# A language-model block on one core: gathered values summed by accumulating transposes, waits between the batches by pair of heads, and the embedding and the merged table moved to the start

## The chip, the cores and the metric

One core of a Trainium2 chip runs the whole program as one launch. The metric is the device time of one execution in microseconds (us). The kernel before was timed three times, and one more execution was profiled; all rows below are of that one.

## The reference, cut to what matters

There are 2 batches of 2048 tokens. Every token gets an embedding of 64 numbers, then an attention, then a product-key layer that is itself followed by a causal attention:

```python
# embedding: rows of three tables, chosen by the token's id
fourier = a_n[token_ids] * cos(ang) + b_n[token_ids] * sin(ang)
base = einsum('bsf,df->bsd', fourier, proj_w) + proj_b
h = einsum('bsd,bsde->bse', base, rule_transform[token_rules[token_ids]])
# first attention: 8 heads, causal, of the normalized h
h = h + attn(layernorm(h))
# product keys: for each token and head the 16 best of 4096 rows, with softmax weights
kv_scores, ind = pk(x)                      # x = layernorm(h)
k = einsum('bnhk,bnhkd->bnhd', kv_scores, keys_table[ind])
v = einsum('bnhk,bnhkd->bnhd', kv_scores, values_table[ind])
# second attention, causal, 8 heads, with these k and v
h = h + (softmax(mask(einsum('bihd,bjhd->bhij', q, k))) @ v) @ Wo
```

## The kernel before, in words

**Tiles.** A tile is 128 tokens, numbered u = 0 to 31; tiles 0 to 15 are the first batch, 16 to 31 the second. Tile u attends to the tiles of its own batch up to itself, so its two attentions (att 1 and 2) cost `blocks(u)` = 1 to 16 blocks of keys for each pair of heads. There are 4 pairs. A group g is four tiles; the embedding is made by groups.

**The steps of one tile.** Embedding by group: GpSimd gathers three table rows for each token (lines 667 to 669, step `em`), VectorE and ScalarE make angles, sines and the Fourier sum (`ea`, `eb`, `ec`), TensorE projects it, and 50 masked products (`rd` on VectorE, `re` on TensorE) apply the rules, whose matrices SP loads in pieces of five (`rules`, line 637). First attention: scores (line 850), their move with mask and minimum (line 1160), exponentials (line 715), transposes of the weights (line 860), the copy (line 721), products with the values (line 873) and the sum (lines 1169 to 1181). Then `q0`, `q1`, `q2` and the choice of the 16 best rows for each head (`c`, 22 steps on VectorE), the weights, and the list of rows for each head (`row`, line 1233).

**Two kinds of heads.** For heads 0 to 5 (NG = 6) GpSimd gathers the chosen rows of `kv_table`, a table in DRAM with a key and its value side by side: 16 gathers of 128 rows for each tile and head, half a head to a slot, four slots (line 681). ScalarE multiplies each by its weight (line 779). TensorE sums the 16 with an identity as the stationary operand (line 950, step `gb`). ScalarE copies the value half to `v2` and the key half to `k_rows` (step `gc`, through `store_kv`, lines 692 to 699); a transpose (line 991) and a copy (line 811) then give `k2T`, which the second attention's scores read. For heads 6 and 7 the whole table is read in 32 chunks (`tab`, `db`, `dc`, `dd`).

**Between the batches.** `k2T` and `v2` have room for one batch. Before a tile of the second batch writes there, `store_kv` waits until the last product with the values of tile 15, pair 3, is done (line 694), for every head.

**What sets the order.** A planner at the head of the program gives each step an engine, a length, a place, needs, and the buffers that it takes and gives. `arrange` runs it as a list: an engine that is free begins, of the steps that are ready and whose buffers are free, the one with the lowest place. The result is a fixed program order for TensorE, ScalarE, VectorE, GpSimd and SP; on the chip each engine runs its own order, with semaphores between them. First attention has place u - 2, second attention u + LATER with LATER = 1.3 (lines 85, 114, 122), the choice u - 1, the gathers their running number, and the embedding's gathers a place between the gathers of earlier tiles.

**The set-up.** A block ahead of all this loads the weights and multiplies them together. In it ScalarE issues the merge of the two tables into `kv_table`, 8 MB each (lines 553 and 554), before it copies the transposed weights. No engine goes on to the main block before the set-up of all engines is done. The first gather and the first table chunk wait for both merge transfers.

```python
# line 667, one of the three gathers of a tile's embedding
pool.indirect_dma_start(e_a[:, e, j, :], None, a_n, at).then_inc(s_emb[e], 16)
# line 694, ahead of each write to v2 and k_rows
if u >= T:
    act.wait_ge(s_pv, no["PE", "pv", 2, T - 1, LAST, halves(T - 1) - 1])
# line 950, step gb
last = nc.tensor.matmul(dst[:, 0:2 * D], ident[:], G[:, n % SLOTS, r % HALF, :],
                        start=r == 0, stop=r == TOPK - 1)
```

## Time and profile before

| | us |
|---|---|
| median of 3 runs | 4747.58 |
| lowest, highest | 4742.51, 4747.68 |
| the profiled execution | 4745.09 |
| its span, first to last instruction | 4743.3 |
| TensorE (PE) busy | 4231.9 |
| VectorE (DVE) busy | 3318.4 |
| GpSimd (POOL) busy | 3168.3 |
| ScalarE (ACT) busy | 2804.1 |

An engine that is busy all the time is not always the one that sets the end, and one that issues transfers is not counted as busy between them. "Issue" in the column of releasers is time in which an engine waited for nothing that the profile shows. The granted clock is a share of TensorE's full speed: 1.00 is 2.4 GHz, 0.50 is 1.2 GHz. PEld is TensorE's load of stationary operands, which overlaps its products. Matmul ends are modelled, so durations of neighbours overlap.

### The profile page before, as it was taken

The page shows a single profiled execution, that of the slowest core. Times are in us where ns is not written, and L with a number is a line of the kernel's source. Part 1 is how long each engine was busy: PE and PEld are TensorE (multiplying, and loading weights), DVE is VectorE, ACT ScalarE, POOL GpSimd, SP SyncE. Part 2 cuts the span into 40 slices and gives each one's busy share as a digit, 9 for nine tenths or more (in the row PEclk, how much of TensorE's full clock was granted, in tenths as well). Part 3 has the DMA queues.
Part 4 walks back from the last instruction along what each step waited for, and adds up shares of the span by engine and source line. Part 5 has one row for each costly group of instructions (what it writes and reads, how often), then busy time and mean ns, then how long its engine had stood idle before and what let it go on. Part 6 is the DMA issues. An engine that isn't in the chain of part 4 may idle for free.

```text
span 4743.3 us, 97484 instructions
## 1 busy us (share of the span) xinstructions
PE 4231.9 (89%) x33353; PEld 3024.1 (64%) x33353; DVE 3318.4 (70%) x13584; ACT 2804.1 (59%) x7546; POOL 3168.3 (67%) x3189
## 2 busy tenths in 40 slices
PE   3577998998999999998998989899988989899898
PEld 1355666666676666666655666666666666666676
DVE  3788877777776777567778678877777674656633
ACT  1345665556666666675655556666666666576565
POOL 3277777777777777764730777777777777766471
PEclk9788999999999999999999999999999999999999
DMA  7033333333223333222321233333333332222231
GB/s 176 20 80 85 85 87 85 80 90 84 80 77 88 84 81 82 81 76 57 86 63 30 81 86 85 89 82 86 85 86 84 82 83 82 79 77 73 62 84 30
DMA packets 511504, 376.20 MB, mean 79 GB/s; under 512 B 198436, under 2 KB 460708, under 8 KB 511012
## 3 DMA queue, kind: packets, MB, share of 16 engines
q0 software_dynamic: 101376, 203.64, 16.5%
q1 hardware_dynamic: 344068, 149.53, 11.3%
q10 hardware_dynamic: 65568, 16.78, 1.6%
q8 instruction: 271, 4.44, 0.4%
q14 instruction: 221, 1.81, 0.1%
HBM read 368.62 MB, written 17.83 MB: 81 GB/s over the span
## 4 chain that ended last, share of the span: by engine, by line
PE 39%; DVE 9%; ACT 6%; issue 2%; POOL 1%; DMA 1%; DVEq 0%; ACTq 0%; POOLq 0%
PE bank L950 8%; PE bank L873 7%; PE bank L850 6%; PE bank L860 6%; PE bank L980 5%; PE bank L969 3%; ACT SS L715 3%; DVE SS L1160 2%; ACT G L779 2%; PE bank L913 1%; POOL G L681 1%; PE bank L970 1%; DVE ranks L1253 1%; DVE pks L1251 1%; DVE E L1269 1%
## 5 line engine op out<-in xcount | busy, mean ns | idle before, releaser
L681 POOL DMA_INDIRECT G<-kv_table,row_u x3072 | 3064.6, 998 | 1367.0 <-issue 890.3
L779 ACT ACTIVATE G<-G,weight 128x128 f32<-128x128 f32 x3072 | 970.5, 394 | 59.1 <-DMA G<-kv_table,row_u 59.1
L721 ACT COPY PT<-bank 128x512 f32<-128x512 f32 (+1 forms) x1152 | 635.2, 559 | 452.7 <-PE bank L860 442.9
L1269 DVE SCALAR_TENSOR_TENSOR E<-bank,E 128x256 f32<-128x256 f32 x1024 | 425.4, 422 | 665.8 <-ACT E L800 647.2
L950 PE MATMUL bank<-G,ident 128*128 128x128 f32 x6144 | 764.8, 286 | 44.9 <-ACT G L779 25.8
L950 PEld LDWEIGHTS bank<-G,ident 128*128 128x128 f32 x6144 | 736.4, 200 | 89.3 <-ACT G L779 50.4
L860 PE MATMUL bank<-ident,SS 128*128 128x128 f32 x4352 | 697.8, 283 | 59.8 <-ACT SS L715 20.8
L980 PE MATMUL bank<-tab,E 128*128 128x128 f32 x4096 | 691.3, 293 | 26.5 <-DVE E L1269 18.3
L980 PEld LDWEIGHTS bank<-tab,E 128*128 128x128 f32 x4096 | 549.1, 195 | 229.2 <-issue 214.1
L715 ACT ACTIVATE SS<-SS,least 128x128 f32<-128x128 f32 (+15 forms) x512 | 610.8, 1196 | 96.8 <-DVE least L1160 96.0
L860 PEld LDWEIGHTS bank<-ident,SS 128*128 128x128 f32 x4352 | 496.7, 143 | 249.3 <-issue 119.8
L800 ACT ACTIVATE E<-bank 128x256 f32<-128x256 f32 x1024 | 386.6, 380 | 428.7 <-PE bank L970 420.6
L1160 DVE CUSTOM_DVE_ANT_0 SS<-bank,causal,least 128x512 f32<-128x512 f32 (+3 forms) x768 | 468.6, 648 | 220.8 <-PE bank L850 202.3
L969 PE MATMUL bank<-dT,sel 128*128 128x256 bf16 x3072 | 517.3, 279 | 56.7 <-DVE E L1269 27.6
L1160 DVE CUSTOM_DVE_ANT_0 SS<-bank,causal 128x512 f32<-128x512 f32 (+3 forms) x512 | 306.9, 637 | 156.9 <-PE bank L850 153.5
L969 PEld LDWEIGHTS bank<-dT,sel 128*128 128x128 bf16 x3072 | 262.1, 99 | 228.1 <-issue 102.0
L850 PE MATMUL bank<-k2T,q 64*128 64x512 f32 (+3 forms) x1280 | 334.4, 597 | 66.6 <-DVE least L1160 65.8
L873 PE MATMUL bank<-PT,v 128*64 128x128 f32 x4352 | 368.7, 289 | 14.7 <-ACT PT L721 14.1
L873 PE MATMUL bank<-PT,x 128*64 128x128 f32 x4352 | 363.4, 287 | 14.1 <-ACT PT L721 13.3
L850 PE MATMUL bank<-x1T,q 64*128 64x512 f32 (+3 forms) x1280 | 327.5, 584 | 44.3 <-DVE least L1160 42.1
L696 ACT COPY v<-bank 128x64 f32<-128x64 f32 x192 | 40.2, 209 | 504.8 <-PE bank L950 504.8
L873 PEld LDWEIGHTS bank<-PT,v 128*64 128x64 f32 x4352 | 230.5, 138 | 134.6 <-issue 78.7
(187 smaller groups left out, 4896.2 us busy)
## 6 DMA issues: line engine op xcount, KB each, us to landing
tab<-kv_table SPq DMA_DIRECT2D x1024, 128.0 KB
G<-kv_table,row_u POOLq DMA_INDIRECT x3072
rule_buf<-in_L_tok_rule_transform SPq DMA_DIRECT2D x160, 80.0 KB
kv_table<-in_L_ffn_keys_table ACTq DMA_DIRECT2D x1, 8192.0 KB, 31.9
kv_table<-in_L_ffn_values_table ACTq DMA_DIRECT2D x1, 8192.0 KB, 62.2
out_rows<-obuf SPq DMA_DIRECT2D x32, 32.0 KB
e_a<-in_L_tok_a_n,ids POOLq DMA_INDIRECT x32, 2.8
e_b<-in_L_tok_b_n,ids POOLq DMA_INDIRECT x32, 2.7
```

The costliest lines, as they stand in the source:

```text
L681: pool.indirect_dma_start(G[:, n % SLOTS, r, :], None, kv_table, bass.IndirectOffsetOnAxis(ap=row_u[:, u % RING, c:c + 1], axis=0),).then_ ...
L715: nc.scalar.activation(p, p, ACT.Exp, bias=least[:, at, e, chunks(g[1]) - 1:chunks(g[1])], scale=-1.0, accum_out=sums[:, at, e:e + 1]).the ...
L721: nc.scalar.copy(PT[:, slot["pt", *g, j], 0:width], X[slot["tr", *g, j]][:, 0:width]).then_inc(s_xa, 1)
L779: last = nc.scalar.mul(G[:, n % SLOTS, r, :], G[:, n % SLOTS, r, :], weight[:, u % RING, h, at:at + 1])
L850: last = nc.tensor.matmul(XS[e][:, 0:n], q, keys, start=True, stop=True)
L860: last = nc.tensor.transpose(dst[:, (2 * i + e) * P:(2 * i + e + 1) * P], SS[:, at:at + P], ident[:])
L873: last = nc.tensor.matmul(Z[e * D:(e + 1) * D, 0:P], v, PT[:, at, (2 * i + e) * P:(2 * i + e + 1) * P], start=t == 0, stop=t == blocks(u) - 1)
L950: last = nc.tensor.matmul(dst[:, 0:2 * D], ident[:], G[:, n % SLOTS, r % HALF, :], start=r == 0, stop=r == TOPK - 1)
L969: nc.tensor.matmul(dst[:, 0:W], sel[:, c, :], dT[:, part, :], start=part == 1, stop=part == 3)
L980: last = nc.tensor.matmul(ACC[:, cols], E[:, n % NE, cols], tab[:, n % TAB_SLOTS, d, :], start=c == 0 and d == 0, stop=c == CHUNKS - 1, sk ...
L1160: V.tensor_tensor_reduce(SS[:, at:at + n * P], XS[e][:, 0:n * P], add, -1.0, least[:, k, e, c - 1:c] if c else -LOWEST, ALU.add, ALU.min, ...
L1269: V.scalar_tensor_tensor(e, X[slot["db", u, c]][:, W:2 * W], 0.0, e, ALU.max, ALU.min).then_inc(s_xv, 1)
```

## The change

- **Products (`gb`).** The gathered block G is now the stationary operand and the identity moves, in transpose mode, and the 16 add up in PSUM: the result is already transposed, keys and values on partitions. The tables' halves are swapped for odd heads (1, 3, 5), so that a pair's keys land where `k2T` wants them. `gc` copies the key half straight to `k2T` and the value half to `vT`; the step `k` transposes the values of a pair back and copies them to `v2`. For heads 6 and 7 it stays as it was.
- **Waits between the batches.** The write to `k2T` waits for the last score of tile 15 of the same pair, the write to `v2` for the last product with the values of the same pair. The scores of the second attention need `gc` of their two heads, the products with the values need `k`.
- **Embedding.** The gathers of group 0 are issued in the set-up, behind the ids; those of groups 1 to 7 come first in GpSimd's main order. Groups 2 to 7 go to the upper end of SS, from there to DRAM (`keep`), and back to SBUF when due (`back`). VectorE's first score there waits once for all six stores.
- **The table.** It is merged in 16 transfers of one head and one table, 1 MB each: one in the set-up, 15 as steps of ScalarE that the planner sets 4.2 us apart. No wait stands between them.
- **Order.** LATER is 1.8; the first tile's choice has place -4; `divide_ids` runs in VectorE's set-up; the planner's lengths of `gb` and `gc` are 1.8 and 0.33 instead of 3.55 and 0.26.

```diff
-    LATER = 1.3
+    LATER = 1.8
+    SOONER = 0.0
+    LATE = 14
+    FIRST = -4.0
...
+    emb_kept = nc.dram_tensor("emb_kept", [GROUPS, P, GT, 2 * D + 1], F32, kind="Internal").ap()
...
                     if att == 2:
-                        needs.append(("ACT", "k", u, p))
+                        needs += [("ACT", "gc", u, 2 * p), ("ACT", "gc", u, 2 * p + 1)] if 2 * p < NG else [("ACT", "k", u, p)]
...
-        at = u - 1.0
+        at = u - 1.0 if u else FIRST
...
             if u >= T:
-                needs.append(("DVE", "y", 2, T - 1, LAST))
-            step(("PE", "gb", u, h), 3.55, u + (h + 1) / NG, needs, [("X", ("gb", u, h))],
+                needs.append(("PE", "s", 2, T - 1, h // 2, chunks(T - 1) - 1))
+            step(("PE", "gb", u, h), 1.8, u + (h + 1) / NG, needs, [("X", ("gb", u, h))],
...
-        place = max(0, (g - 1) * GT - 1) * 2 * NG - 0.5 - (10 if g < 2 else 0)
-        step(("POOL", "em", g), 15.0, place, [("POOL", "em", g - 1)] if g else [], [("EMB", ("emb", g))], [], 2.0)
+        if g:
+            step(("POOL", "em", g), 15.0, g - 100.0, [], [("EMB", ("emb", g))] if g < 2 else [], [], 2.0)
+        if g >= 2:
+            step(("SP", "keep", g), 0.1, g - 100.0, [("POOL", "em", g)], [], [], 3.0)
+            step(("SP", "back", g), 0.1, at - 2.0, [("SP", "keep", n) for n in range(2, GROUPS)], [("EMB", ("emb", g))], [], 3.0)
...
+    for n in range(1, 2 * H):
+        step(("ACT", "table", n), 0.2, n - 100.0, [("ACT", "table", n - 1)] if n > 1 else [], [], [], 4.0)
...
+        def merge_table(act, n):
+            which, h = merges[n]
+            at = 1 - which if h in swapped else which
+            rows = slice(h * HROWS, (h + 1) * HROWS)
+            act.dma_start(kv_table[rows, at * D:(at + 1) * D], (keys_table, values_table)[which][rows, :]).then_inc(s_table, 16)
+
+        staged = lambda g: SS[:, NSS * BANK - (GROUPS - g) * GT * (2 * D + 1):][:, 0:GT * (2 * D + 1)].rearrange("p (t f) -> p t f", f=2 * D + 1)
+        def embedding(pool, g):
+            dst = emb[:, g, :, :] if g < 2 else staged(g)
+            for j in range(GT):
...
+                pool.indirect_dma_start(dst[:, j, 0:D], None, a_n, at).then_inc(s_emb[g], 16)
...
@@ set-up, GpSimd @@
+                pool.wait_ge(s_ids, 32)
+                embedding(pool, 0)
@@ set-up, ScalarE @@
-                act.dma_start(kv_table[:, 0:D], keys_table).then_inc(s_table, 16)
-                act.dma_start(kv_table[:, D:2 * D], values_table).then_inc(s_table, 16)
+                merge_table(act, 0)
@@ SP @@
+                    elif what == "keep":
+                        g, = args
+                        sp.wait_ge(s_emb[g], 16 * 3 * GT)
+                        sp.dma_start(emb_kept[g], staged(g)).then_inc(s_kept, 16)
+                    elif what == "back":
+                        g, = args
+                        sp.wait_ge(s_kept, 16 * (GROUPS - 2))
+                        sp.wait_ge(s_x, no["PE", "ra", g - 2])
+                        sp.dma_start(emb[:, g % 2, :, :], emb_kept[g]).then_inc(s_back[g % 2], 16)
@@ ScalarE, gc @@
-                        store_kv(u, h, X[slot["gb", u, h]][:, 0:2 * D], None).then_inc(s_xa, 1)
+                        pair, src = h // 2, X[slot["gb", u, h]]
+                        if u >= T:
+                            act.wait_ge(s_score, no["PE", "s", 2, T - 1, pair, chunks(T - 1) - 1])
+                        of_k, of_v = (slice(e * D, (e + 1) * D) for e in (h % 2, 1 - h % 2))
+                        nc.scalar.copy(k2T[of_k, pair, u % T * P:(u % T + 1) * P], src[of_k, 0:P])
+                        nc.scalar.copy(vT[of_v, pair, :], src[of_v, 0:P]).then_inc(s_xa, 1)
@@ ScalarE, k @@
+                            if u >= T:
+                                act.wait_ge(s_pv, no["PE", "pv", 2, T - 1, pair, halves(T - 1) - 1])
+                            nc.scalar.copy(v2[:, u % T, 2 * pair:2 * pair + 2, :],
+                                           src[:, 0:P].rearrange("p (h f) -> p h f", f=D)).then_inc(s_xa, 1)
@@ TensorE, gb and k @@
-                            last = nc.tensor.matmul(dst[:, 0:2 * D], ident[:], G[:, n % SLOTS, r % HALF, :],
-                                                    start=r == 0, stop=r == TOPK - 1)
+                            last = nc.tensor.matmul(dst[:, 0:P], G[:, n % SLOTS, r % HALF, :], ident[:],
+                                                    start=r == 0, stop=r == TOPK - 1, is_transpose=True)
-                        nc.tensor.transpose(dst[:, 0:P], k_rows[:, pair * P:(pair + 1) * P], ident[:]).then_inc(s_x, 1)
+                        nc.tensor.transpose(dst[:, 0:P], vT[:, pair, :] if 2 * pair < NG else k_rows[:], ident[:]).then_inc(s_x, 1)
@@ VectorE, scores @@
+                        if not kept and scores_at(g, 1) + u % T * P + P > NSS * BANK - (GROUPS - 2) * GT * (2 * D + 1):
+                            dve.wait_ge(s_kept, 16 * (GROUPS - 2))
+                            kept = True
```

## Rows read from the trace of the kernel before

**Rows 1.** The page: busy time by engine, and GpSimd's in 40 slices.

```profile
PE 4231.9 (89%) x33353; PEld 3024.1 (64%) x33353; DVE 3318.4 (70%) x13584; ACT 2804.1 (59%) x7546; POOL 3168.3 (67%) x3189
...
POOL 3277777777777777764730777777777777766471
```

**Rows 2.** Groups (busy us, mean ns | idle before), then waits (us, times, longest).

```profile
L681 POOL DMA_INDIRECT G<-kv_table,row_u x3072 | 3064.6, 998 | 1367.0 <-issue 890.3 <-PE bank L950 362.4 <-DVE row_u L1233 55.7
...
L950 PEld LDWEIGHTS bank<-G,ident 128*128 128x128 f32 x6144 | 736.4, 200 | 89.3 <-ACT G L779 50.4 <-issue 37.6
...
L860 PEld LDWEIGHTS bank<-ident,SS 128*128 128x128 f32 x4352 | 496.7, 143 | 249.3 <-issue 119.8 <-ACT PT L721 46.0 <-ACT SS L715 41.1
...
POOL G L681 <- issue: 890.3, 2902, 1.9
...
POOL G L681 <- PE bank L950: 362.4, 76, 187.1
```

**Rows 3.** GpSimd's timeline: start, duration, and [idle time before] of five gathers.

```profile
210.54 1.68 POOL L681 DMA_INDIRECT G<-kv_table,row_u  x1 [54.50 <-DVE row_u L1233]
...
2169.35 0.94 POOL L681 DMA_INDIRECT G<-kv_table,row_u  x1 [44.00 <-PE bank L950]
...
2199.22 0.94 POOL L681 DMA_INDIRECT G<-kv_table,row_u  x1 [10.19 <-PE bank L950]
...
2614.92 0.94 POOL L681 DMA_INDIRECT G<-kv_table,row_u  x1 [187.07 <-PE bank L950]
...
4448.38 0.94 POOL L681 DMA_INDIRECT G<-kv_table,row_u  x1 [41.90 <-PE bank L950]
```

**Rows 4.** Windows of line 681, then 667: GpSimd busy (count), clock, DMA.

```profile
0.00:2430.00 2430.00, 1569.69 (x1568) 0.95 0.32 83
...
210.50:2430.00 2219.50, 16.82 (x16) 0.96 0.30 81
```

**Rows 5.** Windows: busy PE, PEld, DVE, ACT, POOL; clock, DMA share, GB/s.

```profile
210.50:500.00 289.50, 217.57 (x1457) 158.29 (x1459) 245.48 (x1061) 131.73 (x412) 223.93 (x216) 0.83 0.30 78
...
2425.00:2615.00 190.00, 166.47 (x1262) 106.72 (x1263) 157.32 (x730) 97.11 (x205) 2.32 (x4) 0.96 0.13 36
...
4652.00:4743.30 91.30, 79.77 (x665) 53.17 (x663) 29.81 (x88) 48.00 (x94) 0.27 (x1) 0.97 0.05 14
...
500.00:4652.00 4152.00, 3830.40 (x30603) 2758.89 (x30602) 2925.69 (x11961) 2579.61 (x6914) 2890.39 (x2905) 0.98 0.29 80
```

**Rows 6.** Timelines of ScalarE and VectorE up to the first embedding.

```profile
12.60 29.24 ACTq L554 DMA_DIRECT2D kv_table<-in_L_ffn_values_table  x1
...
56.43 1.28 ACT L730 ACT_TABLE_LOAD   x1 [0.52 <-PEq L490]
...
75.22 0.43 DVE L1041 TENSOR_TENSOR e_a<-e_a,masked 128x256 f32<-128x256 f32 x1 [12.74 <-DMA rule_i<-in_L_tok_token_rules,ids]
```

**Rows 7.** VectorE's largest group between 157 and 210.5 us.

```profile
L1197 DVE SCALAR_TENSOR_TENSOR masked<-rule_row,base 128x512 f32<-128x512 f32 x14 | 9.6, 689 | 2.7 <-PE bank L913 2.4
```

**Rows 8.** GpSimd's timeline: one of the embedding's gathers.

```profile
102.99 1.14 POOL L668 DMA_INDIRECT e_b<-in_L_tok_b_n,ids  x1 [0.30 <-issue]
```

**Rows 9.** Line 667: its transfers' time from issue to landing.

```profile
DMA to landing us min/median/max: 2.4/2.8/5.8
```

**Rows 10.** TensorE's timeline: products, four transposes, one transpose.

```profile
2033.55 3.84 PE L950 MATMUL bank<-G,ident 128*128 128x128 f32 x32
...
2039.47 0.60 PE L860 MATMUL bank<-ident,SS 128*128 128x128 f32 x4
...
2048.78 0.27 PE L991 MATMUL bank<-ident,k_rows 128*128 128x128 f32 x1
```

**Rows 11.** Windows of line 950: PE busy, PEld busy, clock, DMA.

```profile
500.00:4652.00 4152.00, 702.29 (x5716) 676.22 (x5717) 0.98 0.29 80
```

**Rows 12.** ScalarE's groups of two copies that change.

```profile
L696 ACT COPY v<-bank 128x64 f32<-128x64 f32 x192 | 40.2, 209 | 504.8 <-PE bank L950 504.8
...
L811 ACT COPY k2T<-bank 128x128 f32<-128x128 f32 x128 | 34.0, 266 | 20.7 <-PE bank L991 19.5 <-issue 0.9
```

157 lines of the change are left out of this document (89 added, 68 removed).

## The prediction

> **What bounds the kernel now.** I read the page first: TensorE busy 89% of the span, GpSimd 67% [rows 1]. GpSimd's share misleads. One gather takes 998 ns, 3072 of them 3064.6 us, and 890.3 us more lie in 2902 gaps called issue, 0.307 us each [rows 2]: GpSimd cannot start the next one sooner. So a gather costs 1.305 us, and all of them 4007 us of the 4743.3. The line of 40 slices shows it: GpSimd stands at 7 nearly everywhere, which is its full rate, but for a slow start, a hole in slices 18 to 22 and an uneven end [rows 1].
>
> The waits of GpSimd price the rest: 362.4 us until the products of line 950, which empty the gather slots, and 187.1 us of it in one wait [rows 2]. The timeline places them: 44.00 and 10.19 us near 2170 and 2199, 187.07 us up to 2614.92, 41.90 us up to 4448.38 [rows 3]. The first three, 241 us, are the border between the two batches: by 2430 us 1568 gathers are done [rows 4], 32 more than a batch has, which is as many as the four slots hold. There `store_kv` (line 692) waits for the last read of the first batch's values.
>
> The windows say who is late: from 500 to 4652 us TensorE is busy 3830.4 of 4152 us, 92.3%, at a granted clock of 0.98 [rows 5]. In the border's hole it is 166.47 of 190 us busy: it works off the second attention that it owes. So two limits lie close together, the issue of gathers and TensorE's program order, and both have to be eased.
>
> **The change, part by part.** *The account of GpSimd before*: first gather at 210.54 [rows 3]; 4007 us of gathers; 48 embedding gathers among them (16 of line 667 in that stretch, and as many of lines 668 and 669) [rows 4], at 1.05 us (16.82 by 16) and 0.30 us of gap each, so 64 us; 91 us from the end of the gathers to the end of the span [rows 5]. That leaves 371 us of stalls, 241 at the border and 130 elsewhere.
>
> *First gather.* ScalarE's second merge transfer holds its queue for 29.24 us in the set-up [rows 6]. With one part of 16 there, that goes: copies and products of the weights follow the transposes at once, and the set-up ends near 29 instead of 56.4 us, minus 27. VectorE then waited 12.74 us for the first embedding rows, up to 75.22 [rows 6]. They are now asked for when the ids have landed and are there; the ids' division moves into the set-up too. Together minus 41 us up to the first attention. Behind it, between 157 and 210.5 us, VectorE also did other tiles' work, 9.6 us of it rule masks [rows 7]; with their scores, sums and normalizing I count 18 us (an estimate: twice that row, less 1). Place -4 sets tile 0's choice before it: minus 18, bounds 0 and 25. That gives 151 us. The other claim on that moment is GpSimd's: 84 embedding gathers now stand ahead of it, at 1.24 us (0.94, as most gathers take [rows 3], and 0.30) or 1.44 us (1.14 and 0.30 [rows 8]): 104 to 121 us, from 29 to 133 or 150 us. Both claims meet at 151. Upwards: rule pieces now load while the merge runs; the slowest embedding row took 5.8 us to land [rows 9], a piece lasts five masks of 0.69 us [rows 7] or, with their gaps, about 3.7 us, and ten late pieces would cost 20 us; the stores of embeddings on SP's queue wait for GpSimd and hold the rule loads behind them, some 5 us twice. I take 151, between 136 and 180.
>
> *Embedding out of the gathers' stretch*: minus 64 us, for the waits of the 48 go with them. Six stores and six loads of 264 KB take their place (129 words by 4 tiles by 128 partitions); the DMA engines stand at a share of 0.29 [rows 5]. The wait of VectorE for the stores comes once; only scores in the upper part of SS need it, and these begin with the longer rows.
>
> *The products.* Before, 16 float32 products are 32 passes: 3.84 us. Four transposes of the scores take 0.60 us, one transpose of the same shape 0.27 [rows 10], so one more costs 0.11 us and 16 take 1.92: half. Of the 702.3 us of line 950 between 500 and 4652 us [rows 11], 351 go (bounds: nothing, and the rival with open loads). Their loads are now of G, but the scores' transposes load their data too, at 143 ns against 200 [rows 2], and the price of loads that don't overlap is a rival below. ScalarE's two copies of some 209 ns become two of 64 partitions by 128, nearest to the 266 ns of the k copies [rows 12]: plus 22 us in 192 pairs, on an engine busy 59% [rows 1], so nothing.
>
> *Two limits after.* TensorE: 3830 less 351 is 3479 us, at 92.3% a stretch of 3770 instead of 4152; with the start 59 us earlier the span would be 4743 - 59 - 382 = 4302. GpSimd: 151 + 4007 + stalls + tail. At the border the wait is now by pair: `gb` of the new batch's first two heads needs only the last score of pair 0, not the sum of pair 3. I leave 50 us of the 241 (bounds 0 and 180), since second attention still runs late there, and LATER 1.8 instead of 1.3 sets it further back in the order. Of the 130 elsewhere, which come where TensorE is full, I leave 60 (0 to 130). The tail: 86 of 91 us (60 to 110). The added waits of ScalarE on scores hold its copies behind them, but TensorE's order has already passed that score when it makes the product. Sum: 151 + 4007 + 110 + 86 = 4354. The later limit counts. The profiled run stood at 4745.1, 1.8 above its span, the median 2.5 above that; I say 4354.
>
> **A rule against it.** The trace shows TensorE at a mean granted clock of 0.83, a mix of its two levels of 1.2 and 2.4 GHz, where it was busy 217.57 of 289.5 us, and at 0.98 where it was 92.3% busy [rows 5]; the forecast's 3479 us in a stretch of 4152 - 330 = 3822 is 91%, so by the rows the clock stays near 0.98. The Trainium skill (TensorE: Matmul & The Clock Gate, Part 4: PE-mode transpose) says that transposes do not count as work that keeps the full clock; by that rule the mix with 3072 more of them would lose clock, and the span would be that of the rival called clock, some 4504 us. The trace neither bears this out nor excludes it: in the border's hole, with hardly a product, the clock was 0.96 at 88% busy [rows 5].
>
> **The rivals.**
> - *No stalls left.* Both limits are easy and the gathers run through: 151 + 4007 + 0 to 20 + 75 = 4245. For it: GpSimd ran without stalls for long stretches. Against: TensorE would have to be 94% busy. 0.14.
> - *The border stays.* TensorE's order still owes tile 15's second attention when slot 4 is full; pair 0's last score then comes perhaps 120 us before the whole tile's end and the hole shrinks to some 150 us instead of 50: 4454. For it: TensorE was behind throughout [rows 5], and LATER grows. 0.18.
> - *The start does not come earlier.* The merge in parts, the rules and the 84 gathers are in each other's way, and the first gather stays at 200 or so: 4354 + 50 = 4405. 0.08.
> - *Clock.* TensorE falls from 0.98 to 0.93 by its thinner work: 3479 us becomes 3666, the stretch 3972, the span 4743 - 59 - 180 = 4504. 0.07.
> - *Slower: loads in the open.* Each accumulating transpose waits for its own load of G: 16 times 0.200 and 0.27 us is 7.5 us in place of 3.84 [rows 2, 10], plus 660 us of TensorE time over some 180 products in the stretch (5716 passes by 32 [rows 11]), a stretch of 4865 and a span near 5400. The point from which this decides: with the start's 59 us given back, TensorE may grow by 54 us, 0.30 us for each product, so over 4.14 us a product the change is slower. Against: the scores' transposes, with loads of the same size, follow each other at 0.11 us. 0.03.
>
> **How the numbers follow.** The forecast, 4354 with its own range of 4290 to 4420, has 0.50. The range 4225 to 4490 takes in the first three rivals and leaves out the clock and the open loads, and the edges of the others. Faster 0.95: all but the open loads and a clock that falls to 0.88 or lower, where TensorE's stretch is as long as before. 0.2% (9.5 us) is about what a measurement of this kernel can tell from no change; within it 0.01; slower 0.04.
>
> **What would show it.** The first gather at 136 to 180 us; no embedding gather between row gathers; the set-up's end near 29 us; 3072 passes on the product's line where there were 6144, groups of 16 in some 1.9 us; GpSimd's waits for that line down from 362 to about 100 us, the longest below 60; TensorE 89 to 92% busy in the long stretch at 0.97 of the clock. I am wrong if one wait at the border is over 100 us, if the clock falls under 0.93 between 500 us and the end, or if row gathers cost more than 1.32 us each.

## The result, and the profile after

The changed kernel takes 4589.76 us (median of 4 runs, 4588.63 to 4592.68), the kernel before 4747.63 beside it: a ratio of 0.967, 95% interval 0.965 to 0.969. The forecast was 4354 us with a range of 4225 to 4490. So the direction was right, but only 158 of the 394 us came. The profiled execution took 4588.7 us, 1.9 above its span.

The page, as [rows 1] before:

```profile
PE 3964.2 (86%) x30281; PEld 2715.4 (59%) x30281; DVE 3308.1 (72%) x13584; ACT 2847.8 (62%) x7546; POOL 3152.4 (69%) x3189
...
POOL 7477777777777677654744777777677777777670
```

TensorE lost 268 us of busy time: the product's line lost 353 (764.8 to 411.5 us), and all other lines together grew by 86. GpSimd's line starts earlier, its end is fuller, but the hole in the middle is still there. The groups and waits, as [rows 2]:

```profile
L748 POOL DMA_INDIRECT G<-kv_table,row_u x3072 | 3051.6, 993 | 1287.4 <-issue 892.1 <-PE bank L1031 159.8 <-PE bank L939 112.1
...
L1031 PE MATMUL bank<-ident,G 128*128 128x128 f32 x3072 | 411.5, 292 | 58.8 <-DVE E L1337 35.6 <-ACT G L839 8.5 <-ACT PT L779 5.9
...
L1031 PEld LDWEIGHTS bank<-ident,G 128*128 128x128 f32 x3072 | 372.5, 151 | 107.8 <-issue 76.8 <-ACT G L839 29.9
...
POOL G L748 <- PE bank L1031: 159.8, 52, 93.8
...
POOL G L748 <- PE bank L939: 112.1, 63, 26.5
```

TensorE's timeline has one product, as in [rows 10]:

```profile
1520.99 1.97 PE L1031 MATMUL bank<-ident,G 128*128 128x128 f32 x16
```

The product has half its passes, 16 in 1.97 us where 32 took 3.84, and each loads in 151 ns, nearer to the 143 of the scores' transposes than to the old 200 [rows 2]. GpSimd waits less for the product (159.8 us against 362.4), but now 112.1 us for line 939, the transposes of the scores. Its timeline, as [rows 3]:

```profile
181.86 1.68 POOL L748 DMA_INDIRECT G<-kv_table,row_u  x1 [41.45 <-DVE row_u L1301]
...
2000.78 0.94 POOL L748 DMA_INDIRECT G<-kv_table,row_u  x1 [26.46 <-PE bank L939]
...
2171.64 0.94 POOL L748 DMA_INDIRECT G<-kv_table,row_u  x1 [24.98 <-PE bank L961]
...
2450.96 0.94 POOL L748 DMA_INDIRECT G<-kv_table,row_u  x1 [93.81 <-PE bank L1031]
```

The border's long wait is 93.81 us instead of 187.07, and smaller ones stand ahead of it, behind whatever TensorE had in its order just then. The windows (busy PE, PEld, DVE, ACT, POOL; clock, DMA share, GB/s), as [rows 5]:

```profile
470.00:4479.40 4009.40, 3560.42 (x27543) 2453.38 (x27542) 2912.53 (x11996) 2608.11 (x6873) 2829.02 (x2857) 0.95 0.30 81
...
4479.40:4586.80 107.40, 88.83 (x706) 53.85 (x706) 32.71 (x101) 57.19 (x103) 0.00 (x0) 0.95 0.01 2
```

From 470 us to the last gather TensorE is busy 3560.42 of 4009.4 us, 88.8% at a clock of 0.95, where it was 92.3% at 0.98 before. The forecast's account, term by term (a gather is 993 ns and a gap of 892.1 / 2888 = 0.309 us, so 1.302):

| us | before | forecast | after |
|---|---|---|---|
| first gather | 210.5 | 151 | 181.9 |
| 3072 gathers | 4007 | 4007 | 4000 |
| embedding gathers among them | 64 | 0 | 0 |
| stalls of GpSimd | 371 | 110 | 298 |
| end of gathers to end | 91 | 86 | 107 |

Of the 233 us missed, 188 are stalls, 31 the first gather, 21 the tail. The stalls are what has to be explained.

At the start, the timelines of ScalarE and VectorE, as [rows 6]:

```profile
30.05 4.27 ACTq L517 DMA_DIRECT2D kv_table<-in_L_ffn_keys_table  x1
34.35 1.28 ACT L790 ACT_TABLE_LOAD   x1 [5.38 <-issue]
...
36.31 0.42 DVE L1106 TENSOR_TENSOR emb<-emb,masked 128x256 f32<-128x256 f32 x1 [3.06 <-ACT masked L790]
...
56.06 0.69 DVE L1265 SCALAR_TENSOR_TENSOR masked<-rule_row,base 128x512 f32<-128x512 f32 x1 [2.79 <-PE bank L994]
```

The embeddings are there in time, but the third merge part holds ScalarE's queue for 4.27 us ahead of the sine, and the rules then wait in pieces. The first attention's first scores begin at 104.62 us on TensorE, where they began at 133.69.

### The profile page after: what moved, and what is told of

It reads as the page before. It is cut to its first block, busy times and chain, and to the rows that moved or that the text cites. A ratio compares the mean times of both kernels' runs of the same rounds, so it can differ in the third digit from the quotient of the medians.

```text
span 4586.8 us, 91460 instructions
## 1 busy us (share of the span) xinstructions
PE 3964.2 (86%) x30281; PEld 2715.4 (59%) x30281; DVE 3308.1 (72%) x13584; ACT 2847.8 (62%) x7546; POOL 3152.4 (69%) x3189
## 4 chain that ended last, share of the span: by engine, by line
PE 32%; DVE 10%; ACT 5%; issue 2%; POOL 1%; DMA 0%; DVEq 0%; ACTq 0%; POOLq 0%
PE bank L954 6%; PE bank L929 6%; PE bank L939 6%; PE bank L1061 4%; PE bank L1031 3%; PE bank L1050 3%; ACT SS L773 2%; DVE SS L1228 2%; ACT G L839 1%; PE bank L994 1%; POOL G L748 1%; ACT PT L779 1%; DVE E L1337 1%; PE bank L1051 1%; DVE ranks L1321 1%
## 5 line engine op out<-in xcount | busy, mean ns | idle before, releaser
L748 POOL DMA_INDIRECT G<-kv_table,row_u x3072 | 3051.6, 993 | 1287.4 <-issue 892.1
L1061 PE MATMUL bank<-tab,E 128*128 128x128 f32 x4096 | 714.7, 301 | 123.1 <-DVE E L1337 122.3
L939 PE MATMUL bank<-ident,SS 128*128 128x128 f32 x4352 | 717.3, 288 | 89.5 <-ACT PT L779 37.2
L1061 PEld LDWEIGHTS bank<-tab,E 128*128 128x128 f32 x4096 | 572.2, 202 | 291.3 <-issue 284.6
L939 PEld LDWEIGHTS bank<-ident,SS 128*128 128x128 f32 x4352 | 507.9, 146 | 315.4 <-issue 153.7
L773 ACT ACTIVATE SS<-SS,least 128x384 f32<-128x384 f32 (+15 forms) x512 | 610.7, 1196 | 102.3 <-DVE least L1228 101.7
L1031 PE MATMUL bank<-ident,G 128*128 128x128 f32 x3072 | 411.5, 292 | 58.8 <-DVE E L1337 35.6
L1031 PEld LDWEIGHTS bank<-ident,G 128*128 128x128 f32 x3072 | 372.5, 151 | 107.8 <-issue 76.8
L929 PE MATMUL bank<-x1T,q 64*128 64x512 f32 (+3 forms) x1280 | 340.1, 604 | 70.5 <-DVE least L1228 67.8
L1265 DVE SCALAR_TENSOR_TENSOR masked<-rule_row,base 128x512 f32<-128x512 f32 x400 | 271.1, 689 | 126.8 <-PE bank L994 116.6
```

Source lines behind the costliest of these rows:

```text
L748: pool.indirect_dma_start(G[:, n % SLOTS, r, :], None, kv_table, bass.IndirectOffsetOnAxis(ap=row_u[:, u % RING, c:c + 1], axis=0),).then_ ...
L773: nc.scalar.activation(p, p, ACT.Exp, bias=least[:, at, e, chunks(g[1]) - 1:chunks(g[1])], scale=-1.0, accum_out=sums[:, at, e:e + 1]).the ...
L929: last = nc.tensor.matmul(XS[e][:, 0:n], q, keys, start=True, stop=True)
L939: last = nc.tensor.transpose(dst[:, (2 * i + e) * P:(2 * i + e + 1) * P], SS[:, at:at + P], ident[:])
L1031: last = nc.tensor.matmul(dst[:, 0:P], G[:, n % SLOTS, r % HALF, :], ident[:], start=r == 0, stop=r == TOPK - 1, is_transpose=True)
L1061: last = nc.tensor.matmul(ACC[:, cols], E[:, n % NE, cols], tab[:, n % TAB_SLOTS, d, :], start=c == 0 and d == 0, stop=c == CHUNKS - 1, sk ...
```

## Experiments

The kernel before was timed again beside each run; its median lay between 4742.4 and 4749.0 us, so a difference of some 5 us between two of these runs says nothing.

Some edits of the change stand in neither the forecast nor the shortened diff above: the planner's needs of the rule loads, of the first gather and of the dense heads' copy at the border, and one that became the main one. It is the planner's entry for the loads of the table that the dense heads 6 and 7 read. Before, each load needed the load ahead of it, so a plan with a landing of 4.0 us spread 32 loads over a tile. Now it needs the chunk whose buffer it takes over:

```diff
-                needs = [("SP", "tab", u, c - 1)] if c else [("SP", "tab", u - 1, CHUNKS - 1)] if u else []
-                step(load, 0.1, place - 0.2, needs, [("TAB", ("tab", u, c))], [], 4.0)
+                n = u * CHUNKS + c - TAB_SLOTS
+                step(load, 0.1, place - 0.2, [("PE", "dc", n // CHUNKS, n % CHUNKS) if n >= 0 else ("ACT", "table", 2 * H - 1)], [("TAB", ("tab", u, c))], [], 4.0)
```

The semaphore waits on the chip are the same with either entry. Only the order that the planner writes differs.

### The front alone (e1_front_alone)

The embeddings kept, the merge in parts, FIRST and the new loads' entry, on the old products, old border waits, LATER 1.3.

> The front part alone (embedding gathered early and kept, the table merged in parts, FIRST) on the old kernel: old products of two passes, old border waits, LATER 1.3. Theory of the forecast: it is worth the gathers that leave the stream (62 us) and the earlier first gather (the changed kernel's trace shows 181.9 us, 28.6 us earlier), so 4747.6 - 62 - 29 = 4657 us, and the products and waits then bring the other 67 us of the 158 measured. Rival: GpSimd's stream was held by TensorE's order and not by its own gathers, so the 62 us come back as stalls, and only the 29 us of the start stay: about 4715 us.

4898.94 us, 1.032 (1.030 to 1.034) of the kernel before. Neither theory: the half that looked like a pure gain of GpSimd's time makes the kernel 150 us slower. GpSimd's timeline at the border:

```profile
2704.85 0.95 POOL L745 DMA_INDIRECT G<-kv_table,row_u  x1 [162.40 <-PE bank L1016]
```

That is the longest of eight waits of 25 us and more between 1780 and 2705 us.

### LATER at 1.3 again (e2_later13)

```diff
-    LATER = 1.8
+    LATER = 1.3
```

> The changed kernel with LATER at 1.3 again: the second attention placed half a tile earlier. Theory 'order': the later place makes the second attention of tiles 13 to 15 finish late, and that is what the 94 us wait of GpSimd at 2451 us is; with 1.3 that wait falls to under 40 us and the time to about 4530 us. Rival 'TensorE is full': the work owed at the border is the same whatever its place, so the time stays within 25 us of 4590 us, and the wait at the border stays over 70 us or is handed to other places.

4654.08 us, 64 slower than the changed kernel. The long wait at the border did fall under 40 us, as the first theory said:

```profile
2454.60 0.94 POOL L748 DMA_INDIRECT G<-kv_table,row_u  x1 [30.90 <-PE bank L1031]
```

But the time went the other way, against both theories: GpSimd's waits for line 939 grew from 112.1 to 182.4 us, and those for line 961 from 35.2 to 86.0. So the later place makes the one long wait, as the forecast said, and spares more than that elsewhere.

### Plain products in the changed kernel's order (e3_plain_products)

```diff
-                                                    start=r == 0, stop=r == TOPK - 1, is_transpose=True)
+                                                    start=r == 0, stop=r == TOPK - 1)
```

> The changed kernel with plain accumulating multiplications in place of the accumulating transposes: same order of every engine's instructions, same operands, two passes a product again (its rows are those of the old product: 249 ns against 134 ns each, +353 us of TensorE). Theory 'work': TensorE's busy time bounds, so the time goes back by most of the 353 us that the stream can't hide: between 4650 us (what the front leaves) and 4850 us, clock between 500 us and the end .96 or above. Rival 'clock': the transposes lower the granted clock and so give back what they save; without them the clock is .98 again and the time stays within 40 us of 4590 us.

4904.35 us, above the ranges of both theories: the transposes are worth 315 us here, of 367 by which the product's busy time grows (411.5 to 778.5 us). The clock theory is out, and so is the first theory's sign of 0.96 or above. Up to the last gather:

```profile
470.00:4799.70 4329.70, 3903.46 (x30562) 2801.02 (x30562) 2927.33 (x12027) 2626.17 (x6923) 2836.79 (x2865) 0.95 0.29 76
```

Without the transposes TensorE is 90.2% busy in this order, and the clock is 0.95 as with them. The time is that of the front alone, within 6 us.

### The same length without transposes (e4_matmul_products)

```diff
-                            last = nc.tensor.matmul(dst[:, 0:P], G[:, n % SLOTS, r % HALF, :], ident[:],
-                                                    start=r == 0, stop=r == TOPK - 1, is_transpose=True)
+                            last = nc.tensor.matmul(dst[:, 0:2 * P], sel[:, r, :], sel[:, 0:2, :],
+                                                    start=r == 0, stop=r == TOPK - 1)
```

> The changed kernel with each accumulating transpose replaced by a plain bf16 multiplication of 256 columns of a constant (the gathered rows are waited for but not used, so keys and values of the sparse heads are those of the constant): the same count, the same order and about the same length (some 110 to 130 ns each), but not a transpose. Theory 'clock': the fall from .98 to .95 in the granted clock is that of the transposes, and is worth (571 - 355) / 2 = 108 us of work at full clock: with plain multiplications the clock is .98 and the time near 4480 us. Rival: the clock falls because TensorE waits more often for the other engines; then it stays at .95 and the time within 25 us of 4590 us.

4594.43 us. This kernel leaves the gathered rows out of its sums. The group of the product and the window from 470 us to 4479.4:

```profile
L1031 PE MATMUL bank<-sel 128*128 128x256 bf16 x3072 | 402.1, 289 | 58.8 <-DVE E L1337 35.1 <-ACT G L839 9.1 <-ACT PT L779 6.2
```

```profile
470.00:4479.40 4009.40, 3547.80 (x27567) 2396.06 (x27566) 2913.30 (x12000) 2610.88 (x6881) 2830.99 (x2857) 0.95 0.31 81
```

As many instructions, as long, in the same order, and no transpose among the products (those of the scores stay): the clock is 0.95 again and the time the same. So the products' transposes are not what lowers the clock. It goes with the order, in which TensorE waits more: 88.8, 90.2 and 88.5% busy in the three kernels that share it.

### The front with the old loads' entry (e5_front_old_loads)

```diff
-[("PE", "dc", n // CHUNKS, n % CHUNKS) if n >= 0 else ("ACT", "table", 2 * H - 1)]
+[("SP", "tab", u, c - 1)] if c else [("SP", "tab", u - 1, CHUNKS - 1)] if u else [("ACT", "table", 2 * H - 1)]
```

> The front part alone, as in the first run, but the planner's entry for the loads of the dense head's table is the old one again (each load after the load before it, not after the chunk that frees its buffer). Theory 'pace of the dense head': nothing else of the front costs; its early loads let the dense head run at once in each tile (tile 0's dense head ended 5 us ahead of its last gather, against 38 us behind it before) and so took TensorE from the first attention, which started 148 us ahead of tile 12's gathers where it had been 457 us ahead. With the old entry the front is worth what the forecast said: 4747.6 - 62 - 29 = 4657 us. Rival: the early gathers, the merge's traffic or FIRST cost the 150 us themselves; then it stays near 4890 us.

4763.24 us: this one entry of the planner is worth 136 us (130 when each run is set against the kernel before that was timed beside it). But 4763 is not 4657; it is 1.004 (1.003 to 1.006) of the kernel before. Two counts at 1000 us show what the entry does: TensorE's instructions on `x1T` (the first attention's scores and the products that make its q) and its passes of the dense head's sum. The first run, then this one (PE busy and count, clock):

```profile
0.00:1000.00 1000.00, 57.50 (x256) 0.89 0.39 99
...
0.00:1000.00 1000.00, 158.61 (x896) 0.89 0.39 99
```

```profile
0.00:1000.00 1000.00, 85.58 (x376) 0.91 0.37 95
...
0.00:1000.00 1000.00, 126.14 (x728) 0.91 0.37 95
```

With loads free to come early, the planner lets the dense head run early: 168 passes more by then, and 120 instructions less of the first attention. That lag is nearly made up by 1800 us (608 instructions against 632), and the border is no better with the old entry:

```profile
2588.32 0.94 POOL L745 DMA_INDIRECT G<-kv_table,row_u  x1 [169.69 <-PE bank L1016]
```

What shrinks are waits elsewhere: GpSimd's for the transposes of the scores (line 926) from 194.3 to 28.8 us, and TensorE's at the dense sum, for the operand E that VectorE makes (line 1046), from 78.9 to 13.6.

### Paced loads in the changed kernel (e6_paced_loads)

The edit of the fifth run, in the changed kernel, with 3.7 for 4.0.

> The changed kernel with the planner's entry for the table's loads one behind another again, each counted at 3.7 + 0.1 us, so that the 32 loads of a tile are spread over about 122 us, the length of a tile's 96 gathers (the run-time waits are the same). Theory 'pace of the dense head': the first attention gets ahead of the gathers again, GpSimd's wait at the border (94 us) falls under 50 us and the time by 50 to 100 us, to between 4490 and 4540 us. Rival: with the short products the dense head's place no longer matters; the time stays within 25 us of 4590 us.

4527.22 us, 63 less, inside the first theory's range of time, but the border's wait only fell from 93.81 to 83.43 us, where the theory wanted under 50. The same two counts, changed kernel first:

```profile
0.00:1000.00 1000.00, 74.55 (x320) 0.89 0.39 101
...
0.00:1000.00 1000.00, 165.20 (x920) 0.89 0.39 101
```

```profile
0.00:1000.00 1000.00, 88.21 (x376) 0.90 0.38 96
...
0.00:1000.00 1000.00, 138.70 (x784) 0.90 0.38 96
```

The first attention gets ahead by 56 at 1000 us, but it does not keep that: by about 1720 us both have done 632. So the 63 us are the border's by some 10 at most. TensorE's wait for E at the dense sum, changed kernel first, and GpSimd's for the transposes of the scores (112.1 us in the changed kernel) show where they come from:

```profile
PE bank L1061 <- DVE E L1337: 122.3, 113, 4.0
```

```profile
PE bank L1061 <- DVE E L1337: 16.1, 15, 3.3
...
POOL G L748 <- PE bank L939: 21.7, 29, 9.6
```

In the changed kernel's order TensorE stands at the dense sum until VectorE has made E. That GpSimd's waits are these passed on is likely, but not shown.

### First attention three tiles ahead (e7_paced_ahead)

```diff
-    LATER = 1.8
-    SOONER = 0.0
+    LATER = 1.4
+    SOONER = 0.2
...
-    front_at = lambda u: u - 2.0
+    front_at = lambda u: u - 3.0
...
-                step(load, 0.1, place - 0.2, [("PE", "dc", n // CHUNKS, n % CHUNKS) if n >= 0 else ("ACT", "table", 2 * H - 1)], [("TAB", ("tab", u, c))], [], 4.0)
+                step(load, 0.1, place - 0.2, [("SP", "tab", u, c - 1)] if c else [("SP", "tab", u - 1, CHUNKS - 1)] if u else [("ACT", "table", 2 * H - 1)], [("TAB", ("tab", u, c))], [], 3.6)
```

> The changed kernel with paced loads (3.6 us), the first attention placed three tiles ahead of its gathers (place u - 3.0), LATER 1.4 and SOONER 0.2. Theory 'order': TensorE does the first attention of tiles 13 to 15 while it still has room, and owes less at the border: GpSimd's border wait under 40 us, PE busy over 91% between 470 us and the end of the gathers, time between 4400 and 4480 us. Rival 'coupled engines': the score banks and VectorE bound what TensorE does in a stretch, whatever the order; PE stays at 89% and the time over 4540 us.

4405.98 us (4403.32 to 4408.59), 0.929 (0.927 to 0.930) of the kernel before: 184 us under the changed kernel by the planner's numbers alone. All signs of the first theory came. GpSimd's slices, then its largest groups, the border's wait and the long window:

```profile
PE 3904.5 (89%) x30281; PEld 2672.3 (61%) x30281; DVE 3313.6 (75%) x13584; ACT 2834.8 (64%) x7546; POOL 3176.6 (72%) x3189
...
POOL 7477777777777776667667777777777777666772
```

```profile
L748 POOL DMA_INDIRECT G<-kv_table,row_u x3072 | 3075.5, 1001 | 1123.1 <-issue 886.0 <-PE bank L1031 88.5 <-DVE row_u L1301 54.4
...
L1031 PE MATMUL bank<-ident,G 128*128 128x128 f32 x3072 | 394.1, 284 | 58.3 <-ACT G L839 36.1 <-ACT PT L779 17.6 <-DVE total L1245 2.5
```

```profile
2321.42 0.94 POOL L748 DMA_INDIRECT G<-kv_table,row_u  x1 [18.59 <-PE bank L1031]
```

```profile
470.00:4338.80 3868.80, 3547.70 (x27930) 2447.80 (x27930) 2925.87 (x11989) 2614.17 (x6908) 2853.53 (x2858) 0.97 0.32 85
4338.80:4405.30 66.50, 49.09 (x366) 30.88 (x366) 15.32 (x47) 30.25 (x65) 0.00 (x1) 0.86 0.01 4
```

The hole is gone: the border's wait is 18.59 us. The count on `x1T` up to about 1725 us, in the changed kernel, the sixth run and this one, shows the first attention really ahead now:

```profile
0.00:1724.30 1724.30, 151.17 (x632) 0.92 0.36 93
...
0.00:1720.10 1720.10, 154.96 (x632) 0.93 0.36 93
...
0.00:1728.00 1728.00, 167.12 (x704) 0.94 0.36 93
```

Four numbers were changed at once, and no run tells how much each brought. TensorE does the same work in 3869 us instead of 4009, 91.7% busy at a clock of 0.97. By the forecast's account: first gather 183.2, gathers 3072 times (1.001 + 886.0 / 2895) = 4015, stalls 4338.8 - 183.2 - 4015 = 141, tail 66.5.

### The merge behind the first rules (e8_merge_later)

```diff
-    [("ACT", "table", n - 1)] if n > 1 else []
+    [("ACT", "table", n - 1)] if n > 1 and n != 3 else [("ACT", "table", 2), ("ACT", "rx", 0)] if n == 3 else []
```

> The changed kernel with the last 13 of the 16 parts of the merge put behind the first group's rules (before, they were issued from 42 us on). Theory 'merge beside the rules': the rule phase (44.6 to 91.2 us, with 9 us of waits for the rule loads) goes back to about 37 us, the first gather from 181.9 to about 173 us and the time to about 4581 us. Rival: the first gather moves but the stalls behind it take the gain (within 5 us of 4590 us), or the merge, ending some 60 us later, now ends last and holds the first gather over 185 us.

The first gather comes 9.8 us sooner, as expected, and VectorE's rule masks run on with hardly a wait (the timelines of GpSimd and of VectorE):

```profile
172.02 1.68 POOL L748 DMA_INDIRECT G<-kv_table,row_u  x1 [31.48 <-DVE row_u L1301]
...
49.58 19.01 DVE L1265 SCALAR_TENSOR_TENSOR masked<-rule_row,base 128x512 f32<-128x512 f32 x26 [0.38 <-PE bank L994]
```

The time is 4616.68 us all the same, 27 more, outside the times of both theories: the changed needs gave another order. By the forecast's account the stalls are 311 us instead of 298, the end behind the gathers 114.5 instead of 107.4, and the gathers themselves took 16 us more (998 ns each instead of 993). An earlier start is not a faster kernel.

### Plain products in the good order (e9_plain_ahead)

The edit of the third run in the seventh run's kernel.

> The seventh run's kernel, its order unchanged, with plain accumulating multiplications of two passes in place of the accumulating transposes (+353 us of TensorE). Theory 'TensorE still bounds in the better order': its 3904 us of busy time become about 4258 us, and at a share of 90 to 93% of the time that gives between 4580 and 4730 us. Rival: with the first attention far ahead the gathers bound, and TensorE's extra work fits beside them: under 4500 us.

4691.7 us, in the first theory's range: with the order good, the transposes are worth 286 us of the 355 by which the product's busy time grows (394.1 to 749.5 us).

```profile
470.00:4624.50 4154.50, 3866.27 (x30852) 2773.80 (x30852) 2941.68 (x12005) 2621.30 (x6937) 2861.13 (x2864) 0.98 0.30 80
```

TensorE is 93.1% busy (92.3% in the kernel before), and GpSimd waits for the product again: 219.9 us, where it was 88.5 in the seventh run.

### The old border waits in the good order (e10_border_last)

```diff
-                needs.append(("PE", "s", 2, T - 1, h // 2, chunks(T - 1) - 1))
+                needs.append(("DVE", "y", 2, T - 1, LAST))
...
-                            act.wait_ge(s_score, no["PE", "s", 2, T - 1, pair, chunks(T - 1) - 1])
+                            act.wait_ge(s_pv, no["PE", "pv", 2, T - 1, LAST, halves(T - 1) - 1])
```

> The seventh run's kernel with the old waits at the border: the first products, keys and values of the second sequence wait for the whole second attention of tile 15, not for its pair. Theory of the forecast: the waits by pair are worth most of the border's 187 us, so with the old ones GpSimd's border wait is 120 to 180 us (18.6 us in the seventh run) and the time 4500 to 4570 us. Rival: the border was TensorE's debt, which the order has paid; the old waits then cost under 40 us, time under 4450 us.

```profile
2457.81 0.94 POOL L748 DMA_INDIRECT G<-kv_table,row_u  x1 [150.32 <-PE bank L1031]
```

4521.72 us: 116 us more, a border wait of 150.32 us, as the first theory said. The planner wrote a new order to the old needs, so the 116 us are those of the waits and the order together. The forecast's reason for the border holds: the waits by pair remove it, once TensorE's order lets pair 0 come early.

### The order alone, on the kernel before (e11_before_ahead)

```diff
-    LATER = 1.3
+    LATER = 1.4
...
-            place = u - 2.0 if att == 1 else u + LATER
+            place = u - 3.0 if att == 1 else u + LATER
...
-                step(load, 0.1, place - 0.2, needs, [("TAB", ("tab", u, c))], [], 4.0)
+                step(load, 0.1, place - 0.2, needs, [("TAB", ("tab", u, c))], [], 3.6)
```

> The kernel before with the planner's numbers of the seventh run alone: first attention three tiles ahead, LATER 1.4, the loads counted at 3.6 us; old products, old front, old border waits. Theory 'TensorE is full': it was 92% busy already at a clock of .98, so the order alone is worth under 40 us: 4710 to 4760 us. Rival 'order alone': the border wait falls from 187 us to under 60 us and the time by over 80 us, under 4670 us; then the gain of the seventh run is no merit of the products.

4773.22 us, 1.007 (1.005 to 1.009), outside both theories. The order alone (without SOONER, which this kernel does not have) gains nothing on the old products; the border's wait falls to 148.79 us, and GpSimd's waits for line 860 grow from 21.5 to 103.8 us and those for line 880 from 18.6 to 71.8.

```profile
2613.78 1.09 POOL L681 DMA_INDIRECT G<-kv_table,row_u  x1 [148.79 <-PE bank L950]
```

```profile
500.00:4652.00 4152.00, 3810.18 (x30437) 2750.63 (x30437) 2916.12 (x11953) 2563.03 (x6862) 2869.18 (x2884) 0.97 0.29 79
```

TensorE is about as full as in [rows 5]: 3810.18 of 4152 us.

### Both findings together (e12_paced_late_merge)

```diff
-    front_at = lambda u: u - 2.0
+    front_at = lambda u: u - 3.2
...
-                step(("POOL", "g", u, h, half), 10.1, n, needs, [("G", ("g", n))], [], 0.1)
+                step(("POOL", "g", u, h, half), 10.1 + (45 if n == 0 else 0), n, needs, [("G", ("g", n))], [], 0.1)
...
-        step(("ACT", "table", n), 0.2, n - 100.0, [("ACT", "table", n - 1)] if n > 1 else [], [], [], 4.0)
+        step(("ACT", "table", n), 0.2, n - 100.0, ([("ACT", "table", n - 1)] if n > 1 else []) + ([("ACT", "rx", 0)] if n == 3 else []), [], [], 4.0)
```

> The seventh run's idea with the two findings of the front: 13 of the 16 merge parts behind the first group's rules, and the planner told that the first gathers land 45 us later than it thought; first attention 3.2 tiles ahead, loads at 3.5 us, the dense head's place 0.15 tile earlier, SOONER from tile 15 on. Theory: first gather at 172 us (10 us earlier, as in the eighth run) and the stalls no larger than the seventh run's: 4380 to 4400 us. Rival: an order so close to the seventh's gives no more, and the earlier start is lost in stalls: 4406 us or more.

4409.3 us, not told apart from the seventh run. The first gather stood at 178 us, not at 172, and a wait of 25 us followed at 248.

### The products alone (e13_products_alone, e14_products_ahead)

The kernel before with the new products, waits and the planner's numbers of the sixth or the seventh run. The merge:

```diff
-                act.dma_start(kv_table[:, 0:D], keys_table).then_inc(s_table, 16)
-                act.dma_start(kv_table[:, D:2 * D], values_table).then_inc(s_table, 16)
+                for which, table in enumerate((keys_table, values_table)):
+                    to, of = (x[0:6 * HROWS, :].rearrange("(h e r) f -> h e r f", e=2, r=HROWS) for x in (kv_table, table))
+                    for e in range(2):
+                        at = (which + e) % 2
+                        act.dma_start(to[:, e, :, at * D:(at + 1) * D], of[:, e, :, :]).then_inc(s_table, 16)
...
```

> The other half alone: the old front (embeddings gathered between the tiles, the merge in few large transfers at set-up, six of them here, since the odd sparse heads' columns are swapped) with the new products, keys, values, border waits and LATER 1.8, and the loads counted one behind another at 3.7 us. It differs from the sixth run (4527 us) by the front alone. Theory of the forecast: the front is worth the 62 us of embedding gathers and the 29 us of the earlier start, whatever the products: 4618 us. Rival: the front gives GpSimd time that TensorE can't use (with the old products it was worth nothing, +20 us): 4500 to 4560 us.

> The same half with the planner's numbers of the seventh run (first attention three tiles ahead, LATER 1.4, the last two tiles 0.2 sooner, loads at 3.6 us); it differs from the seventh run (4406 us) by the front alone. Theory: there GpSimd's stream runs with few stalls (some 120 us behind the first gather), so its own time bounds and the front is worth its 62 + 29 us in full: 4497 us. Rival: TensorE bounds there too (90% busy), and the front is worth under 30 us: under 4440 us.

4763.56 and 4710.49 us, outside every range, since the runs tested something else: the six transfers held ScalarE's queue to 252.87 us, and the first gather came at 420.8 and 426.3 us. ScalarE's timeline of the second:

```profile
12.58 58.64 ACTq L560 DMA_DIRECT2D kv_table<-in_L_ffn_keys_table  x2
71.25 57.88 ACTq L561 DMA_DIRECT2D kv_table<-in_L_ffn_keys_table  x1
```

So the next two take the merge in parts.

### Only the embedding gathers moved back (e15_em_between, e16_em_ahead)

```diff
-                for which, table in enumerate((keys_table, values_table)):
...
+                merge_table(act, 0)
...
+    for n in range(1, 2 * H):
+        step(("ACT", "table", n), 0.2, n - 100.0, [("ACT", "table", n - 1)] if n > 1 else [], [], [], 4.0)
```

> The thirteenth run's kernel with the merge in 16 parts as in the changed kernel, since its six large transfers held ACT's queue for 240 us and put the first gather off to 420.8 us. What is left of the old front is that GpSimd gathers the embeddings between the tiles (62 us of its stream) and the first group's only after set-up; it differs from the sixth run (4527 us) by that alone. From its first gather to its end the thirteenth run took 4760 - 421 = 4339 us, the sixth 4526 - 182 = 4344 us. Theory 'TensorE bounds in the poor order': the embedding gathers there cost nothing but the 13 us of the first group ahead of the rules, 4530 to 4550 us. Rival 'GpSimd's own time counts': 4527 + 62 = 4589 us or more.

> The same in the seventh run's order: it differs from the seventh run (4406 us) by the embedding gathers between the tiles alone. From first gather to end the fourteenth run took 4713 - 426 = 4287 us, the seventh 4405 - 183 = 4222 us. Theory: with TensorE's order good, GpSimd's own time bounds, and the embedding gathers cost their 50 us in the stream and 13 us at the start: 4455 to 4480 us. Rival: TensorE bounds there as well, and the gathers fit beside it: under 4430 us.

In the sixth run's order 4531.98 us, 5 us more than without embedding gathers in the stream: they cost nothing that can be told. In the seventh run's order 4485.44, 79 us more, a little over the theory's range (4455 to 4480): they cost nearly in full. The spans differ by 75.3 us: 15 up to the first gather (198.2 against 183.2), 55 from there to the last, 5 behind it. The pairs are not quite alike otherwise: the fifteenth and sixteenth runs have the old place of the first tile's choice and the old division of the ids as well, and every engine's order is written anew. GpSimd's waits for the product, the sixteenth run's first:

```profile
POOL G L697 <- PE bank L980: 60.5, 55, 4.8
```

```profile
POOL G L697 <- PE bank L980: 116.9, 53, 86.5
```

In the good order (the seventh run's) the longest is 4.8 us, and GpSimd's own time bounds. In the poor one (the sixth run's) an 86.5 us wait at the border swallows whatever GpSimd saved before.

## Why the prediction was right or wrong, point by point

- **First gather, 151.** Measured 181.9, past the upper bound. The set-up ended at 29 us as said, and the 12.74 us wait [rows 6] went. But the first attention began only 29 us earlier (104.62 against 133.69 us), 12 less than the 41 of the forecast: merge parts held ScalarE's queue ahead of the sine, and rule loads came late. The eighth run, with 13 parts moved behind the rules, shows 9.8 us of it. From there to the first gather it is 77 us, as before: the 18 us for place -4 were nothing. With FIRST at -1 the planner writes the changed kernel's order instruction for instruction the same. The estimate took a place for an order; an engine that is free still begins what is ready.
- **The products, minus 351.** Right for the product: half the passes, 16 in about 2 us, worth 286 us (ninth run against the seventh) to 315 (third against the changed kernel). The rival of open loads is out. But the 3479 us that the forecast gave TensorE in the long stretch came out at 3560.42, since its other instructions took longer, at a lower clock (a transpose of the scores 288 ns on the mean, where it took 283); in the seventh run, at 0.97, it is 3547.70.
- **Embedding, minus 64.** Right as a sum, but counted beside the stalls, as if the two were independent. The gathers cost 5 us, no more than noise, where TensorE's order holds the border (fifteenth run) and 79 where it doesn't (sixteenth). With the old products, the whole front is worth nothing (fifth run, 20 us slower).
- **Stalls, 110.** This is the step that failed: "I leave 50 us of the 241", and 60 of the 130. Measured 298 in all. The forecast took TensorE's 92.3% as a property of the engine and laid the shorter work into it; but the share belongs to an order, and in the changed kernel's it was 88.8%. The order changed in every engine, also through an entry for the table's loads that the forecast did not price. That entry made TensorE wait for VectorE at the dense sums, 122.3 us against 16.1 without it (sixth run: 63 us). And with the first attention only two tiles ahead TensorE still owed work at the border (seventh run: 121 more, for all its numbers together; there the share is 91.7%, as the forecast had it). "The border stays" was the nearest rival, by its mechanism; at 93.81 us its wait was under the 150 it named, and the time beyond its 4454.
- **LATER.** The forecast counted 1.8 against the border. Rightly so for the one wait, which is 30.90 us with 1.3; but the time is then 64 us longer (second run), by waits elsewhere that the forecast did not set against it.
- **The tail, 86.** Measured 107.4, near the upper bound; 66.5 in the seventh run.
- **Clock.** The mean from 470 us on fell to 0.95, more than half of the way to the 0.93 of the rival called clock, and it went with that rival's reason, thinner work. The rule of the Trainium skill (TensorE: Matmul & The Clock Gate, Part 4: PE-mode transpose), that transposes do not keep the full clock, is not borne out for the products: plain multiplications in their place left 0.95 (third run, and at the same length and time the fourth), and the seventh run has 0.97 with all its transposes.
- **What would show it, and wrong if.** The set-up's end, the 3072 passes and the gathers without embeddings among them came. The first gather, GpSimd's waits for the product (159.8 us for about 100, the longest 93.81 for 60), TensorE's share (88.8% for 89 to 92) and the clock (0.95 for 0.97) did not. Yet none of the three signs of being wrong spoke: the border's one wait stayed just under 100 us, the clock over 0.93, a gather at 1.302 us. Several middling stalls, none over the bound, made the difference, and no sign was set on their sum.

With the stalls at 141 us, the seventh run comes to 4406: the account's other terms (183, 4015, 66.5) stand within 32 us of the forecast's. What the change makes possible was about as forecast; the order that came with it let less than half through.

What stays open: why the front on the old products, with the old loads' entry, is 20 us slower than before rather than equal. Its order differs in all engines, and no run took that apart. Nor did any run set the new products alone into the kernel before with its order kept. Whether other numbers of the planner are better still than the seventh run's is open too.

## What to carry to other kernels

Parts of a change don't add up where two limits lie close together: the order alone cost 31 us, the front with the old entry 20, order, front and waits by pair without the transposes gave 1% (ninth run), and all together gave 337 us. Where a list planner writes the program, read every changed need and landing time as an edit of all engines' order, and price it by how much of the work that will be due at the next border is already done. A count of instructions shows it if it is taken shortly before the border: at 1000 us the sixth and seventh runs stand at 376 and 380, at about 1725 us at 632 and 704. And re-tune the places after a cost has changed: the last 184 us were four lines of the planner.

## What the runs showed of the hardware

- Accumulating transposes of float32 blocks follow each other at 1.97 us for 16 with their loads, and add up in PSUM under start and stop, as plain products do.
- Large transfers held ScalarE's queue while it issued them: two of 3 MB, each in three pieces of 4096 rows, for 58.64 us together and the 2 MB one behind them for 57.88 (fourteenth run), where the second 8 MB transfer of the old merge held it for 29.24 [rows 6]. Of the sixteen parts of 1 MB in the changed kernel four took under 1 us and the others 3.1 to 6.2.
- The granted clock went with TensorE's busy share and not with the products' transposes: 0.95 in the changed kernel (88.8% busy) and in its two copies with plain products (90.2 and 88.5%), 0.97 in the seventh run (91.7%), 0.98 in the ninth (93.1%).
